# Turning the order of two steps in each slot, on TensorE and on ScalarE

### Which function is being tuned?

```python
scores, idx = jax.lax.top_k(sim, PK_TOPK)
...
final_scores, pk_idx = jax.lax.top_k(score, FINAL_TOPK)
final_indices = jnp.take_along_axis(index, pk_idx, axis=-1)
final_scores = jax.nn.softmax(final_scores, axis=-1)
...
k = jnp.einsum('bhnk,bhnkd->bhnd', kv_scores, keys_table[ind])
v = jnp.einsum('bhnk,bhnkd->bhnd', kv_scores, values_table[ind])
```

### Which lines change?

In each slot PE issues `overs` of this slot ahead of `exponents` of the slot before, and ScalarE issues `over_limit` of this slot ahead of `weights` of the slot before and of the keeps. The instructions and their waits are the same.

```diff
@@ TensorE, period @@
                 for s in range(SLOTS):
                     late = s < 2 and carried
                     zlate = s < 1 and carried
+                    if main:
+                        overs(b, s)
                     if main and s >= 1 or zlate:
                         exponents(b + (-1 if zlate else 0), (s - 1) % SLOTS)
-                    if main:
-                        overs(b, s)
                     if main and s >= 2 or late:
                         product_part(b + (-1 if late else 0), (s - 2) % SLOTS, 0)
                         product_part(b + (-1 if late else 0), (s - 2) % SLOTS, 1)
@@ ScalarE, period @@
                     zlate = s < 1 and carried
+                    if main:
+                        over_limit(b, s)
                     if main and s >= 1 or zlate:
                         weights(b + (-1 if zlate else 0), (s - 1) % SLOTS)
                     if s in (1, 17, 33, 49) and (carried if s < 16 else main):
...
                     for g in range(GH):
                         if main and s == SUMS[g][-1] + 1:
                             keep_gathered(b, g)
-                    if main:
-                        over_limit(b, s)
```

### What does the profiler show before the change?

One profiled execution on the slowest core, in us unless ns is written; L12 is line 12 of the kernel. 1 busy time (PEld: TensorE's weight loads), 2 busy tenths in 40 slices (PEclk: granted clock), 3 DMA queues, 4 the chain that ended last, 5 costly groups with the idle time before them and its releaser, 6 DMA issues.

```text
span 17612.8 us, 261382 instructions
## 1 busy us (share of the span) xinstructions
PE 13397.9 (76%) x71228; PEld 10390.9 (59%) x71228; DVE 10470.6 (59%) x39940; ACT 7416.4 (42%) x17286; POOL 10063.1 (57%) x9220
## 2 busy tenths in 40 slices
PE   4777777777777777777777778777777777777777
PEld 3656556556565555565656656556556665565565
DVE  6656656566566566565665656656656566566562
ACT  2444444444444444444444444444444444344443
POOL 2555555556556556555555556555655555556565
PEclk6888888888888888888888888888888788788888
DMA  2444434444444344343443444444434444344343
GB/s 80 115 114 113 114 108 115 118 110 119 114 112 118 108 115 122 107 116 109 116 117 107 118 111 120 117 113 116 116 108 117 115 112 116 105 116 122 107 116 95
DMA packets 1643030, 1984.06 MB, mean 113 GB/s; under 512 B 527806, under 2 KB 1129022, under 8 KB 1628990
## 3 DMA queue, kind: packets, MB, share of 16 engines
q1 hardware_dynamic: 1346366, 1359.69, 27.2%
q0 software_dynamic: 294912, 604.57, 13.2%
HBM read 1898.00 MB, written 65.01 MB: 111 GB/s over the span
## 4 chain that ended last, share of the span: by engine, by line
PE 38%; another core or an unknown queue 20%; DVE 15%; issue 13%; ACT 8%; DMA 4%; SPq 1%; DVEq 0%; ACTq 0%
PE bank L890 9%; PE bank L926 6%; DMA moving<-keyspace 4%; PE bank L913 4%; ACT bank L1158 3%; PE bank L907 3%; PE bank L767 2%; PE bank L814 2%; PE bank L875 2%; ACT weight L1164 2%; PE bank L896 1%; PE bank L949 1%; PE bank L851 1%; DVE decay L1484 1%
## 5 line engine op out<-in xcount | busy, mean ns | idle before, releaser
L695 POOL DMA_INDIRECT gath<-in_table_dram,rowsT x9216 | 10062.9, 1092 | 7503.4 <-PE bank L926 3775.8
L890 PE MATMUL bank<-weight,rowtab 128*128 128x256 f32 x12288 | 3919.7, 450 | 0.0
L1164 ACT ACTIVATE weight<-bank 128x512 f32<-128x512 f32 x3584 | 2129.3, 594 | 2782.6 <-PE bank L913 1536.2
L890 PEld LDWEIGHTS bank<-weight,rowtab 128*128 128x128 f32 x12288 | 2814.0, 230 | 825.2 <-issue 196.6
L926 PEld LDWEIGHTS bank<-spread,gath 128*128 128x128 f32 x18432 | 2868.0, 223 | 202.3 <-issue 14.5
L913 PE MATMUL bank<-moving,pick_b 96*128 96x512 bf16 x3584 | 1583.5, 442 | 1730.9 <-ACT bank L1158 1282.0
L926 PE MATMUL bank<-spread,gath 128*128 128x96 f32 x18432 | 2773.9, 301 | 15.6 <-issue 15.3
L1158 ACT ACTIVATE bank<-bank,seventeen 128x512 f32<-128x512 f32 x3584 | 2379.1, 664 | 545.9 <-issue 408.5
L907 PE MATMUL bank<-moving,pick_b 96*128 96x512 bf16 x3584 | 1590.2, 444 | 420.4 <-DMA moving<-keyspace 256.4
L913 PEld LDWEIGHTS bank<-moving,pick_b 96*128 96x128 bf16 x3584 | 400.9, 112 | 2268.3 <-ACT bank L1158 1545.6
L1731 DVE TENSOR_REDUCE negmax<-bank 128x1 f32<-128x128 f32 x512 | 147.8, 289 | 2601.6 <-remote 1389.4
(11 more groups left out here) (266 smaller groups left out, 20279.7 us busy)
## 6 DMA issues: line engine op xcount, KB each, us to landing
rowtab<-in_tableD_dram SPq DMA_DIRECT2D x2048, 256.0 KB
wide<-states SPq DMA_DIRECT2D x512, 512.0 KB
moving<-keyspace SPq DMA_DIRECT2D x3072, 64.0 KB
gath<-in_table_dram,rowsT POOLq DMA_INDIRECT x9216
moving<-keyspace SPq DMA_DIRECT2D x3072, 32.0 KB
pix<-in_x_dram SPq DMA_DIRECT2D x64, 1024.0 KB
pix<-in_x_dram SPq DMA_DIRECT2D x128, 512.0 KB
keyspace<-split SPq DMA_DIRECT2D x192, 256.0 KB, 2.0
```

The costliest lines, as they stand in the source:

```text
L695: pool.indirect_dma_start(out=gath[:, u % RING, j, :], out_offset=None, in_=table, in_offset=bass.IndirectOffsetOnAxis(ap=rowsT[k][:, col: ...
L890: last = mm(dense_ps[:, 0:TOK], rowtab[:, r, s % 2 * 2 + half, :], weight[s % 2][:, half * TOK:(half + 1) * TOK], start=(s % 16 == 0 and h ...
L1164: af(weight[s % 2][:], zd_ps[s % 2][:], ACT.Exp, scale=-1.0).then_inc(weight_ready, 1)
```

### What were the times without the change?

| what | value |
| --- | --- |
| median of 3 runs | 17549.33 us (17534.83 to 17637.0) |
| profiled execution, its own time | 17614.6 us |
| profiled execution, its span | 17612.8 us |
| PE matmul busy | 13397.9 us, 76% |
| VectorE busy | 10470.6 us, 59% |
| GpSimd busy | 10063.1 us, 57% |
| ScalarE busy | 7416.4 us, 42% |
| chain that ended last | PE 38%, another core or an unknown queue 20%, VectorE 15%, issue 13%, ScalarE 8%, DMA 4% |

### Faster or slower?

Change in run time: +0.59%.

The changed kernel is slower: 17709.9 us median of 10 runs against 17594.47 us of the kernel before in 10 runs, a ratio of 1.0059 with a 95% interval of 1.0045 to 1.0073, thus 104 us. (The ratios here are the ones on record and not quotients of the two medians, which lie 115 us apart.) The forecast was 17450 us, and 17709.9 us lies above its range, which ended at 17610 us. The profiled execution took 17659.71 us, its span is 17657.9 us, and the mean granted clock fell from 0.823 to 0.819. The two profiled executions are only 45 us apart, so the traces hold less than half of the difference.

The account below looks back on a forecast made before the run. Where the change acts, PE and ScalarE were taken to bound each other, handing one slot back and forth. 167 us gained by the keeps less 64 us lost at key waits, net 103 us gained, gave 17450 us, range 17330 to 17610 us.

Parts of the forecast that it names:

- the ring between PE and ScalarE: PE's opening waits for ScalarE's second operation of the slot before; claimed kept by the turned order, nothing moving in most slots.
- The keeps gain 167 us: Keeps move from between weights and limit to behind both; PE was to gain 0.39 of 434 us, 167 us.
- the share of slots in which PE waits, 0.39: PE's waits for the limit at its slot opening, 1380 / 3584, taken as the part of keep time PE feels.
- 434 us of keeps: On ScalarE, 207 us of work in 576 keep instructions plus 227 us of waiting ahead of them.
- Exponents behind the counts cost 64 us at the waits for keys: Exponents and weights of the slot before now come behind PE's 107 waits for keys, about 594 ns each: 64 us lost.
- The strongest way to a slower kernel: Key buffers freed late: each of 107 key waits brings another, 531.1 less 167 us, 17913 us; slower by over 1%: 0.08.

### Why was the prediction wrong?

**Main cause.** The turned order of the two steps makes the kernel slower, not the new place of the keeps: with the order turned and the keeps left where they were, the kernel took 1.0064 times as long, as against 1.0059 for the whole change. The runs split the cost into PE's turn (the counts of a slot ahead of the exponents of the slot before) and ScalarE's turn on top of it (the limit ahead of the weights of the slot before).

Turning PE alone cost 0.28%, 49 us. What the traces show of it is what stands behind a wait for keys. Once in an image, at slot 16, PE waits 6 to 7 us for keys. Before, PE's exponents and ScalarE's weights of the slot before were done ahead of that wait; now they are behind it, and PE does the exponents at half clock. From the end of the wait to PE's opening of slot 17 it takes 4.14 us instead of 3.76 us (4.15 us with PE alone turned), 24 to 28 us in 64 images. With seven key buffers, and thus no waits for keys, the whole cost of the change was gone: 0.9985, with about 0.0036 either way, instead of 1.0059.

Turning ScalarE as well cost another 0.36%, 62 us (the two intervals together leave about 0.3% either way; between the medians of these two kernels, on one chip, it is 92 us). With it the ring between PE and ScalarE grew, the way from PE's opening of a slot through ScalarE's two operations to its next opening: 1.633 us before and 1.738 us after in the 140 or so tightest slots of 3472. In a third of all slots PE's opening waits for ScalarE's second operation. Turning PE alone left the ring at 1.63 us, and the stretch behind the wait for keys is as long with ScalarE turned as without (4.14 and 4.15 us), so the ring is the one difference found between these two kernels. Its price by itself is not shown: the tightest slots make 15 us in the trace. A copy that lengthens the ring by 0.30 us cost 0.62%, but it also takes 0.3 us of ScalarE's own time in each slot. A narrow copy, 0.09 us of that time, already cost 0.3% outside the ring, while it gained 0.3% inside.

Point by point:

- *The turned order keeps the ring between PE and ScalarE, so nothing moves in most slots.* This is the step that failed: the order alone cost 0.64%, 111 us. The count of operations between two openings of PE is the same, and so are their durations (664 and 594 ns before). But ScalarE overlaps neighbours, and a sum of durations isn't the time of a pair. ScalarE's second operation starts 0.50 us after weights (PSUM to SBUF) and 0.59 us after a limit (PSUM to PSUM), and PE's opening comes 0.71 us after the start of a limit and 0.73 us after that of weights. The old order had the shorter of both. The prediction read duration where the distance between starts was needed.
- *The keeps gain 167 us.* The mechanism exists and the size was too large: moved alone in the old order they gained 0.38%, 66 us. The prediction applied the share of slots in which PE waits, 0.39, to 434 us of keeps (ScalarE's copies of finished sums, with their waits). Its 1380 waits count PE's matmuls and weight loads apart; by slots the share is 0.34, so the count is not what went wrong. Keeps stand in 9 of 56 slots only, and one slot cannot be taken for the average one. More closely, nothing here shows why the gain was so small. In the turned order none of that gain is seen (1.0059 with the keeps moved, 1.0064 with them in place, on two chips), but the intervals leave room for 0.3%.
- *Exponents behind the counts cost 64 us at the waits for keys.* The mechanism is there; that the size held is in part luck. PE's turn alone cost 49 us. The prediction took 0.594 us, ScalarE's time for the weights, at 107 waits, which count PE and its weight loads apart; the trace has one long wait an image and shows some 0.4 us behind each, 24 to 28 us. Where the rest of the 49 us lies was not found.
- *The strongest way to a slower kernel: every wait for keys brings another, 17913 us.* This did not happen. The waits for keys grew by 52 us, from 531.1 to 583.0 us, with PE and its weight loads counted apart, and the keys of slot 16 came no later: 9.81 and 9.83 us after PE's opening of slot 15.

**What stays open.** The measured parts don't add up well: order alone and keeps alone make +0.64% and -0.38%, together +0.26%, and the whole is +0.59%. Seven buffers took away the whole cost although the ring stayed longer; that fits if the keeps' gain, 0.38%, then pays for ScalarE's turn, 0.36%, which no run shows by itself. And a copy of 0.2 us on ScalarE (0.09 us from its start to the next one's) moved the time by 0.3% down inside the ring and 0.3% up outside of it, so single differences of that size carry more than the one cause they are made to test.

### What carries over to other kernels?

Where two engines hand work back and forth, measure the distance from start to start around the ring in a tight slot of the trace; two orders with the same durations can differ by 0.1 us, and here the turn that brought this, ScalarE's, made 62 of the 111 us that the order cost. On an in-order engine, the operation that may have to wait for a DMA belongs behind the ones that needn't: in the old order PE did one slot's exponents before it stopped. A longer wait in the profile is not a cost by itself: PE's idle time ahead of the keys grew by about 1 us an image because PE came to it earlier, and only the 0.4 us behind it were lost. A wait that is taken away pays only as far as the next one behind it: 256.4 us of waits for keys were worth 0.1%, which is within the noise. And work that is added to measure a ring must not add to the engine's own time as well.

### What did the runs show of the hardware?

ScalarE starts the next operation 0.50 us after an exponential of 512 columns from PSUM to SBUF, and 0.59 us after a Relu of 512 columns within PSUM, although the records give them 0.60 and 0.66 us. These are the figures after idle time; in an unbroken row of operations they are 0.48 and 0.57 us, whichever operation follows. PE's opening follows the recorded end of the Relu by 0.056 us and that of the exponential by 0.144 us (medians in tight slots). The Trainium skill, page "ScalarE: Activation LUTs", section "Step-by-step: what each stage is for", calls PSUM the lower-latency destination for an ACTIVATE. The trace agrees for the hand-over at the end, 0.056 against 0.144 us; for the next operation on ScalarE itself the write into PSUM is here the slower neighbour. But the function differs too, and the limit reads its bias from a tile, which the exponential doesn't; no run separates the three.

After the wait of 6 to 7 us for keys PE's matmuls of 512 columns (the counts and exponents) take 0.61 to 0.63 us instead of 0.38 us, and four matmuls of the product 1.91 instead of 1.03 us. The granted clock is 0.50 there and 1.00 ahead of the wait: the lower of the two levels of the clock, 1.2 instead of 2.4 GHz. The mean granted clock was 0.819 in the changed kernel and 0.823 before, and with seven key buffers 0.828 and 0.823, so it moved with the time. PE's busy time, in which a lower clock would show, grew by 15.3 us from the kernel before to the changed one, and the exponents of slot 15, which now run behind the wait, make 14.9 us of that.

There are also stalls in which several engines stand still at once though their work has been released. In this one of the kernel before (ScalarE, then SyncE's queue) the copy at L1190 needed PE's L940, which had ended at 8007.95, and the key load L614 needed PE's L913, which had ended at 8008.74; both started at 8015.3:

```profile
8015.32 0.38 ACT L1190 ACTIVATE qT<-bank 64x256 f32<-64x256 f32 x1 [7.03 <-remote]
...
8015.35 0.59 SPq L614 DMA_DIRECT2D moving<-keyspace  x1
```

"Remote" is what the profile writes where it finds no releaser. Their cause was not looked into; they are in all ten traces.
